# A bound on the row numbers of 8192 indirect gathers

## The chip, the cores and the metric

The kernel runs on one core of one Trainium2 chip. The metric is the time of one execution on the device, in microseconds (us), as the median of the runs. Times inside the kernel come from one execution taken by the hardware profiler.

## What is computed

The reference takes `x` of 16 batches x 512 positions x 128 features. A graph layer comes first (layer norm, two matrix products with batch norms between, added back to `x`). The second part is an attention whose keys and values are looked up in a table, and it is where the time goes:

```python
kv_scores, indices = _pk(x, Wq_pk, pk_keys)          # 16 best of 128 x 128 pairs, for each position and head
ind = indices + offsets[None, None, :, None]         # head h starts at row h * 16384
k = jnp.einsum('bnhk,bnhkd->bnhd', kv_scores, keys_table[ind])
v = jnp.einsum('bnhk,bnhkd->bnhd', kv_scores, values_table[ind])
sim = jnp.einsum('bihd,bjhd->bhij', q, k)            # then causal softmax, times v, times Wo
```

The two tables have 8 x 16384 = 131072 rows of 128 floats each. For each of 16 x 512 positions and 8 heads, 16 rows of both tables are fetched and summed with the softmaxed scores as weights.

## The kernel before, in words

The keys and the values are laid side by side in one table in HBM, `table`, of 131072 rows of 256 floats (1 KB). The positions are cut into 64 tiles of 128, one position per partition. A unit is one tile and one head, so there are 64 x 8 = 512 units. After the graph layer (some 175 us) all engines go through the units:

- VectorE (DVE) finds the 16 best pairs of a unit, four units ahead, and writes the 16 row numbers of each position to `row_index` (line 753, `index_ready`). The number is formed from two halves of 7 bits and the head: the halves give 0 to 16383, and 16384 times the head is added.
- GpSimd (POOL), lines 267 to 277, loops over the 64 tiles (line 267), and in that over the 8 heads, written out. For a unit it waits until the row numbers are there (line 271) and until the unit whose buffer it takes has been summed (line 273; `RING` = 4 buffers), and then issues 16 indirect gathers (line 275, `TOPK` = 16). Lines 270 to 273 belong to this: a register sum for the number that is waited for, and the two waits. Each gather takes column `k` of the row numbers, one number for each of 128 partitions, and fetches 128 rows of 1 KB into `rows`, which is a view of the buffer `big`. It counts up `rows_in[h]` when it has landed.
- PE sums rows 8 to 15 of a unit with diagonal weight matrices (line 533), DVE sums rows 0 to 7 (line 769); both wait for `rows_in[h]`.
- ScalarE (ACT), PE and DVE turn the sums to keys and values, do the attention of the unit before, and add the output projection. SyncE (SP) loads `x` and stores the results.

The order of the gathers is the order of the two loops. Nothing else is issued from POOL in this stage. Lines 257 and 266 (fills) and 260 and 264 (selects that make a unit matrix and a causal mask) run on POOL at the start, and four small fills of constants ahead of them (line 899).

Of the kernel before, what the change touches and what calls it, by code (L numbers as in the profile page):

```python
# [23 lines left out]
HEADS = 8  # L24
# [12 lines left out]
NUM_KV = NUM_KEYS * NUM_KEYS  # L37
# [39 lines left out]
def build(nc, x, adj, vecs, w1t, w2t, wqpk_t, keys_t, wq, table, wo, out):  # L77
# [6 lines left out]
    with ExitStack() as ctx:  # L84
        def sb(name, shape, dt=f32):
            return ctx.enter_context(nc.sbuf_tensor(name, shape, dt))
# [70 lines left out]
        row_index = sb("row_index", [P, HEADS, TOPK], u32)  # L157
# [97 lines left out]
        @block.gpsimd  # L255
        def _(pool):
            pool.memset(ident[:, :], 0.0).then_inc(consts_made, 1)
            pool.memset(causal[:, :], 0.0).then_inc(mask_made, 1)
            pool.wait_ge(consts_made, 1)
            pool.affine_select(out=ident[:, :], in_=ident[:, :], compare_op=ALU.not_equal, fill=1.0, base=0,  # L260
                               pattern=[[-1, P]], channel_multiplier=1).then_inc(consts_made, 1)
            pool.wait_ge(mask_made, 1)

            pool.affine_select(out=causal[:, :], in_=causal[:, :], compare_op=ALU.is_ge, fill=MASKED, base=0,
                               pattern=[[-1, P]], channel_multiplier=1).then_inc(mask_made, 1)
            pool.memset(gnn_out[:, BATCH * TILES * P:], 0.0).then_inc(memsets_made, 1)
            with pool.Fori(0, BATCH * TILES) as t:
                for h in range(HEADS):
                    s = t * HEADS + h
                    pool.wait_ge(index_ready, s + 1)  # L270
                    pool.sem_inc(pool_gate, 1)  # L271
                    pool.wait_ge(combined, s + 1)
                    pool.sem_inc(pool_gate, 1)  # L273
                    for k in range(TOPK):
                        pool.indirect_dma_start(  # L275
                            out=rows[:, h % RING, k, :], out_offset=None, in_=table,
                            in_offset=bass.IndirectOffsetOnAxis(ap=row_index[:, h, k:k + 1], axis=0)
                        ).then_inc(rows_in[h], 16)


# [623 lines left out]
```

## Time and profile before

| | |
|---|---|
| Median of 2 runs | 10464.33 us (10463.76 to 10464.89) |
| Span of the profiled execution, first to last instruction | 10462.4 us |
| Busy: POOL, DVE, PE, ACT | 7753.1, 6454.3, 5536.9, 2910.8 us |
| Gathers of line 275 | 8192, the first at 184.8 us, the last at 10430.8 us |
| Granted TensorE clock, mean | 0.703 |

The span is the time from the first to the last instruction of the profiled execution; the runs' median is 1.9 us above it, and no other time of that execution is given. An engine's busy time leaves out register, branch and semaphore instructions; these stand in the chain of work as POOLq, POOL's sequencer. For a gather, POOL is busy while it writes the descriptors, and the transfer itself comes behind. A gather reads 128 rows of 1 KB; the gathers' queue is q0. The chain of work that ended last is followed back from the last instruction; "issue" in it is time in which an engine waited for nothing that the profile shows. Where the chain comes to a sequencer's instruction in the middle of a gather, it shows that gather cut short.

### The profile page before, as it was taken

Reading aid. Unit: us, or ns where it says so; the run is one execution under the profiler, and the core shown is the slowest. Engines: PE = TensorE matmul, PEld = TensorE weight load, DVE = VectorE, ACT = ScalarE, POOL = GpSimd, SP = SyncE. Lnnn points to the kernel's source line nnn. Section 1 sums busy time; section 2 is a strip of 40 time slices with the busy share of each in tenths; the row PEclk is TensorE's granted clock in tenths of the full one; section 3 lists DMA queues with packets and bytes.
Section 4 is the critical chain, followed back from the end, with each engine's and each line's share of the span. In section 5 each row is a group of like instructions: output and inputs, shape, how many; then the busy total and the mean of one; then the engine's idle time right before and its main releaser. Section 6 shows DMA issues by size and latency. Waiting matters only on the chain.

```text
span 10462.4 us, 92615 instructions
## 1 busy us (share of the span) xinstructions
PE 5536.9 (53%) x18140; PEld 3953.8 (38%) x18140; DVE 6454.3 (62%) x31083; ACT 2910.8 (28%) x9670; POOL 7753.1 (74%) x8201
## 2 busy tenths in 40 slices
PE   6455554555555455554555545555455554545555
PEld 3343333333433333333333333333333333333333
DVE  5666666666666666666666666666666666666666
ACT  3222222222222222222222222222222222222222
POOL 2777777777777777777777777777777777777776
PEclk8676776767667677676767767667676776767667
DMA  2333333333333333333333333333333333333333
GB/s 61 106 107 107 106 107 106 106 107 106 106 106 106 107 106 106 107 106 106 106 106 106 107 106 107 106 106 107 106 106 107 106 107 106 106 107 106 107 106 95
DMA packets 422512, 1096.62 MB, mean 105 GB/s; under 512 B 133680, under 2 KB 158896, under 8 KB 421808
## 3 DMA queue, kind: packets, MB, share of 16 engines
q0 software_dynamic: 393216, 1074.27, 36.0%
q1 hardware_dynamic: 28560, 15.15, 0.5%
q8 instruction: 175, 2.87, 0.1%
q14 instruction: 401, 3.28, 0.1%
q10 hardware_dynamic: 160, 1.05, 0.0%
HBM read 1085.74 MB, written 4.19 MB: 104 GB/s over the span
## 4 chain that ended last, share of the span: by engine, by line
POOL 73%; issue 24%; PE 1%; DVE 1%; POOLq 0%; ACT 0%; DMA 0%; DVEq 0%; ACTq 0%; another core or an unknown queue 0%
POOL big L275 73%; PE bank L473 0%; PE bank L500 0%; PE bank L484 0%; POOLq L270 0%; DMA keys_sb<-keys_t 0%; DVE bank L769 0%; POOLq L273 0%; POOLq L271 0%; PE bank L447 0%; ACT big L323 0%; PE bank L455 0%; PE bank L547 0%; DVE h_stats L645 0%; PE bank L533 0%
## 5 line engine op out<-in xcount | busy, mean ns | idle before, releaser
L275 POOL DMA_INDIRECT big<-table,row_index x8192 | 7751.9, 946 | 2677.9 <-issue 2677.3
L533 PE MATMUL bank<-big,diags 128*128 128x256 f32 x8192 | 2903.6, 516 | 1762.2 <-DMA big<-table,row_index 1695.9
L533 PEld LDWEIGHTS bank<-big,diags 128*128 128x128 f32 x8192 | 2125.1, 270 | 2392.4 <-issue 1804.6
L843 DVE TENSOR_TENSOR bank<-bank,causal 128x128 f32<-128x128 f32 x512 | 153.4, 300 | 3263.2 <-PE bank L547 3263.2
L769 DVE SCALAR_TENSOR_TENSOR bank<-big,weight,bank 128x256 f32<-128x256 f32 x3072 | 1505.0, 490 | 107.9
L366 ACT ACTIVATE diags<-ident,weight 128x128 f32<-128x128 f32 x4104 | 1348.5, 390 | 38.3 <-issue 38.3
L407 ACT ACTIVATE probs<-bank,neg_max 128x512 f32<-128x512 f32 (+3 forms) x512 | 269.8, 527 | 3729.5 <-DVE neg_max L846 3729.5
L558 PE MATMUL bank<-ident,probs 128*128 128x128 f32 x1280 | 285.5, 327 | 1445.1 <-DVE probs L838 1444.8
L581 PE MATMUL bank<-ident,k_now 128*128 128x128 f32 x512 | 215.4, 421 | 1524.5 <-ACT v_store L426 1524.5
L558 PEld LDWEIGHTS bank<-ident,probs 128*128 128x128 f32 x1280 | 153.7, 154 | 1665.6 <-DVE probs L838 1665.6
L581 PEld LDWEIGHTS bank<-ident,k_now 128*128 128x128 f32 x512 | 85.2, 166 | 1810.6 <-ACT v_store L426 1810.6
L419 ACT ACTIVATE probs_t<-bank 128x512 f32<-128x512 f32 (+3 forms) x512 | 223.6, 437 | 1821.9 <-PE bank L558 1821.9
L567 PE MATMUL bank<-probs_t,v_store 128*128 128x128 f32 x2560 | 602.0, 389 | 39.5 <-ACT probs_t L419 24.1
L362 ACT ACTIVATE sum_exp<-cand,neg_best 128x54 f32<-128x54 f32 x516 | 175.6, 340 | 1578.6 <-DVE neg_best L719 1578.6
L547 PE MATMUL bank<-k_store,q_t 128*128 128x512 f32 (+3 forms) x1024 | 598.1, 684 | 4.2 <-ACT q_t L435 3.7
L567 PEld LDWEIGHTS bank<-probs_t,v_store 128*128 128x128 f32 x2560 | 487.6, 274 | 247.5 <-ACT probs_t L419 247.5
L513 PE MATMUL bank<-fold,x_t 128*128 128x256 f32 x1034 | 430.8, 510 | 13.4 <-ACT scores L357 13.1
L563 PE MATMUL bank<-kv_part,ident 128*128 128x256 f32 x1024 | 373.1, 452 | 0.0
L547 PEld LDWEIGHTS bank<-k_store,q_t 128*128 128x128 f32 x1024 | 336.3, 330 | 96.0 <-ACT q_t L435 7.6
L711 DVE TENSOR_TENSOR cand<-top 128x16 f32<-128x16 f32 (+3 forms) x2580 | 285.8, 176 | 17.7
L588 PE MATMUL bank<-wo_sb,att_t 128*128 128x128 f32 x1024 | 289.5, 380 | 5.9 <-ACT att_t L430 5.9
L582 PE MATMUL bank<-x_t,wq_sb 128*128 128x128 f32 x1024 | 281.4, 371 | 0.0
(120 smaller groups left out, 7714.3 us busy)
## 6 DMA issues: line engine op xcount, KB each, us to landing
big<-table,row_index POOLq DMA_INDIRECT x8192, 2.7
x_in<-x SPq DMA_DIRECT2D x67, 64.0 KB, 2.2
v_store<-x SPq DMA_DIRECT2D x16, 256.0 KB, 2.7
out<-result SPq DMA_DIRECT2D x64, 64.0 KB, 2.0
k_store<-adj SPq DMA_DIRECT2D x1, 1024.0 KB, 10.9
diags<-wqpk_t ACTq DMA_DIRECT2D x1, 512.0 KB, 7.6
keys_sb<-keys_t ACTq DMA_DIRECT2D x1, 512.0 KB, 10.0
wq_sb<-wq SPq DMA_DIRECT2D x1, 512.0 KB, 3.7
```

The costliest lines, as they stand in the source:

```text
L275: pool.indirect_dma_start(out=rows[:, h % RING, k, :], out_offset=None, in_=table, in_offset=bass.IndirectOffsetOnAxis(ap=row_index[:, h, ...
L366: one = act.activation(diags[:, j, k, :], ident[:, :], ACT.Copy, scale=weight[:, h, DVE_ROWS + k:DVE_ROWS + k + 1])
L513: mm(ps_scores[:, 0:2 * NUM_KEYS], x2_t[:, j, :], fold[:, h, :, :].rearrange("p s k -> p (s k)"), start=True, stop=True).then_inc(scores_m ...
L533: mm(ps_kv[:, 0:2 * P], diags[:, c % 2, k, :], rows[:, (c % HEADS) % RING, DVE_ROWS + k, :], start=(k == 0), stop=False)
L547: mm(ps_sim[:, 0:(tp + 1) * P], q_t[:, jp, :], k_store[:, hp, 0:(tp + 1) * P], start=True, stop=True).then_inc(sim_ready, 1)
L558: last = nc.tensor.transpose(ps_probs_t[:, m * P:(m + 1) * P], probs[:, m * P:(m + 1) * P], ident[:, :])
L563: mm(ps_kv[:, 0:2 * P], ident[:, :], kv_part[:, :], start=False, stop=True).then_inc(combined, 1)
L567: last = mm(ps_att[:, 0:P], v_store[:, hp, m, :], probs_t[:, m * P:(m + 1) * P], start=(m == 0), stop=(m == tp))
L581: nc.tensor.transpose(ps_turn[:, 0:P], k_now[:, :], ident[:, :])
L588: last = mm(ps_y[:, 0:P], att_t[:, :], wo_sb[:, hp, :], start=(hp == 0), stop=(hp == HEADS - 1))
L711: own.add(v.tensor_tensor(out=cand[:, :, at:at + n * m].rearrange("p q (i j) -> p q i j", i=n), in0=top[:, :, 0, i0:i0 + n].unsqueeze(3).t ...
L769: own.add(v.scalar_tensor_tensor(out=ps_part[:, 0:2 * P], in0=rows[:, r, k, :], scalar=weight[:, h, k:k + 1], in1=ps_part[:, 0:2 * P], op0 ...
```

## The change

Each gather is given a bound for its row numbers and told to leave out a row whose number is above the bound, without an error. Before, it had no bound, and out-of-range numbers were to be an error. The bound is 8 x 16384 - 1 = 131071.

```diff
                         pool.indirect_dma_start(
                             out=rows[:, h % RING, k, :], out_offset=None, in_=table,
-                            in_offset=bass.IndirectOffsetOnAxis(ap=row_index[:, h, k:k + 1], axis=0)
+                            in_offset=bass.IndirectOffsetOnAxis(ap=row_index[:, h, k:k + 1], axis=0),
+                            bounds_check=HEADS * NUM_KV - 1, oob_is_err=False
                         ).then_inc(rows_in[h], 16)
```

In the program that is built from it, the bound stands in a register of POOL, and a register move puts the constant there anew ahead of each gather: 128 moves in the loop's body, 8192 in an execution. The gather names that register, and its error flag is off. No instruction of any engine changes its place, and behind line 276 every line number is one higher than before.

## Rows read from the trace of the kernel before

**Rows 1.** The page's head and its part 1: busy time by engine.
```profile
span 10462.4 us, 92615 instructions
...
PE 5536.9 (53%) x18140; PEld 3953.8 (38%) x18140; DVE 6454.3 (62%) x31083; ACT 2910.8 (28%) x9670; POOL 7753.1 (74%) x8201
```

**Rows 2.** The chain of work that ended last, shares of the span.
```profile
POOL 73%; issue 24%; PE 1%; DVE 1%; POOLq 0%; ACT 0%; DMA 0%; DVEq 0%; ACTq 0%; another core or an unknown queue 0%
```

**Rows 3.** The view of line 275: durations (ns), who waited for it, landing.
```profile
L275 POOL DMA_INDIRECT big<-table,row_index x8192: 942/946/1205, 184.8 to 10430.8; - x200
...
  PE bank L533: 1695.9, 481
...
DMA to landing us min/median/max: 2.6/2.7/3.8
```

**Rows 4.** The chain over a head's end: start us, us, what.
```profile
4909.92 0.95 POOL big L275
4910.86 0.30 issue
4911.17 0.95 POOL big L275
...
4912.14 0.03 POOLq L270
...
4912.21 0.02 POOLq L271
...
4912.31 0.02 POOLq L273
4912.33 0.09 issue
4912.42 0.94 POOL big L275
...
4913.66 0.95 POOL big L275
```

**Rows 5.** The chain over a jump back of the loop.
```profile
968.90 0.95 POOL big L275
...
969.93 0.05 POOLq L267
...
970.15 0.06 POOL big L275
...
970.35 0.02 POOLq L273
970.36 1.04 issue
971.40 0.94 POOL big L275
```

**Rows 6.** The chain at the first gather of the kernel.
```profile
183.60 0.19 DVE row_index L753
...
183.90 0.02 POOLq L273
183.92 0.89 issue
184.81 1.10 POOL big L275
```

**Rows 7.** Groups by line on POOL: busy us, mean ns of one, idle before.
```profile
L260 POOL TENSOR_SCALAR_AFFINE_SELECT ident<-ident 128x128 f32<-128x128 f32 x1 | 0.3, 283 | 0.1
...
L257 POOL MEMSET ident<- 128x128 f32 x1 | 0.2, 204 | 0.3 <-POOLq L899 0.3
...
L899 POOL MEMSET const-uint8-127<- 128x1 uint8 x1 | 0.1, 119 | 0.0
```

**Rows 8.** A stretch of 2000 us (busy us, clock, DMA share, GB/s), and the gathers' queue.
```profile
4200.00:6200.00 2000.00, 1045.66 (x3462) 753.30 (x3462) 1235.31 (x5969) 554.83 (x1865) 1512.94 (x1600) 0.70 0.37 106
...
q0 software_dynamic: 393216, 1074.27, 36.0%
```

## The prediction

> **What bounds the kernel now.** I read the busy time of the engines first. POOL stands at 74% of the span, ahead of DVE's 62% and PE's 53% [rows 1]; that alone names no bound. The chain of work that ended last does: POOL holds 73% of it and "issue", time in which an engine waited for nothing that the profile shows, 24% [rows 2]. Together that is 97%, and the view of one line says what it is: 8192 gathers of line 275, each 946 ns in the median, the first starting at 184.8 us and the last at 10430.8 [rows 3]. So one gather starts every (10430.8 - 184.8) / 8191 = 1.2509 us, and the span is 184.8 + 8191 x 1.2509 + 31.6 us of tail after the last start = 10462.4 [rows 1, 3].
>
> Then I asked what lies in those 1.25 us, since the change touches both parts. In order of time the chain shows 0.95 of gather and 0.30 of issue, over and over [rows 4]. At 4912.14 a head ends, and POOL's sequencer has a register sum (line 270) and two waits (271, 273) to go through; yet the next gather starts 1.25 us after the one before, as everywhere else. At 969.93 the loop jumps back, which adds a branch, and the starts are still at 968.90, 970.15 and 971.40 [rows 5]. Sequencer work between two gathers therefore costs nothing so far. The start of the stage tells why: there the wait of line 273 is over at 183.92, and the first gather begins only 0.89 us later [rows 6]. From the sequencer to the first sign of a gather it takes 0.89 us, and in the steady state line 273 stands only 0.09 us ahead of a gather [rows 4]; that gather must have been sent off before, and the sequencer is one gather ahead of the cores that write the descriptors. Those cores work without a pause, 1.25 us per gather, and they are the bound.
>
> Nothing else is near. In a stretch of 2000 us in the middle, DVE is busy for 1235, PE for 1046, and the DMA engines for a share of 0.37; the gathers' queue takes 36.0% of the 16 engines over the span [rows 8]. PE waits for the gathered rows 481 times, 1695.9 us in all or 3.5 us a time [rows 3]: the consumers wait for POOL, not POOL for them. Whatever one gather gains or loses goes into the time 8192 times: 25.5 ns per gather are 209 us, 2% of the time, which is about what a measurement of this kernel can tell from no change.
>
> **The change part by part.**
>
> The rows moved. The largest row number that the kernel can form is 7 x 16384 + 16383 = 131071, and the bound is 8 x 16384 - 1 = 131071, so no row is beyond it. No descriptor is left out, and the 393216 packets and 1074.27 MB of the gathers' queue [rows 8] stay. Gain from skipping: nothing.
>
> The register move. The bound is a constant that is put into a POOL register ahead of every gather, 8192 times. The trace shows no move; the nearest row is the register sum of line 270, 0.03 us [rows 4]. On the path it would be 8192 x 0.03 = 246 us. What hides it is that the sequencer is a gather ahead. Counted with the 0.89 us of rows 6, at a head's end line 273 is over at 4912.33, its gather could begin at 4913.22, and it begins at 4913.66: 0.44 us to spare. At the jump back line 273 is over at 970.36 (its row starts where the issue of 1.04 us follows), the gather could begin at 971.25, and begins at 971.40: 0.15 us to spare [rows 4, 5, 6]. Only the one move ahead of the first gather of a head or an iteration comes behind those waits, and 0.03 us fits into either. Inside a head there is one move between two gathers and more than 0.44 us to spare. Taken: 0. If that cover were gone: 246 us.
>
> The bound itself, in the code that writes the descriptors. No row of before shows a gather with a bound, so I bound it from both sides by the nearest rows on the same engine [rows 7]. POOL's select of line 260 compares 128x128 positions and fills in 283 ns; a plain fill of the same tile takes 204 (line 257). A compare over 128 rows of 128 thus costs 79 ns. A list of 128 row numbers, one per partition, is 1/128 of that if it is compared as wide as a tile: 79 / 128 = 0.6 ns, or 5 us over the kernel. If the numbers are compared one after the other, 128 steps cost 79 ns, or 647 us. If the list is gone through in a pass of its own, the nearest row is a 128x1 fill, 119 ns, or 975 us; pass and steps together are 198 ns, 1622 us. I take 0.6 ns, and say why: 946 ns for 128 rows is 7.4 ns a row, in which the number is read and an address worked out anyway, so that a compare has its operand at hand, and the nearest row for an operation over a list that is at hand is the wide one. It is a choice and not a measurement: the ends lie at 0.6 and 198 ns.
>
> A rule of the Trainium skill stands on each side here; neither enters the sum. The page "DMA: Bandwidth & Descriptors", section "Anatomy of one DMA - SWDGE (gpsimd) path", calls descriptor generation small and lets one emit many before their cost shows; the trace disagrees about its weight (946 ns of every 1251 are the gather's span on POOL and nothing covers them), but by the rule a compare would drown in it and the time stay at 10464. The page "GPSIMD Engine Reference", section "Performance pitfalls for Q7 kernels", speaks against the change: loop bodies that compare and then select took 2.03 cycles an element, 1.03 when unrolled twice. With that page's 1.2 GHz, and if one row number is one element, my estimate from it is 110 to 217 ns a gather, and the time 11,364 to 12,238. No row here shows such a loop.
>
> The error that goes. Before, a gather could report a row number as an error; after, it can't. If that took a step at the end of every gather, it lies in the 0.30 us between gathers. The nearest rows for one step of that kind are the branch at 969.93, 0.05 us [rows 5], and from one wait to the next, 4912.21 to 4912.31, 0.10 us [rows 4]; they give -410 and -819 us. No row speaks for such a step, and with no bound there was nothing to report on. Taken: 0. A gain of this size would pass through, since PE's wait of 3.5 us per unit of 16 gathers is 0.22 us per gather.
>
> Sum: 10462.4 + 5 (compare) + 0 (move) + 0 (error) = 10467 for the span. The runs' median, 10464.3, is 1.9 above the span of the profiled execution, so the time is 10,469.
>
> **The rivals.**
>
> Slower, by the compare row by row. Place: inside each gather on POOL, whose 946 ns would grow. Price: 79 to 198 ns, so 11,111 (steps), 11,439 (a pass), 12,086 (both). It decides from 25.5 ns on. For it: 7.4 ns a row is long, which looks like row-by-row work, and skipping single rows makes the number of descriptors a thing to be counted. Against it: a compare needs no new operand. The compare loops that the Trainium skill's "GPSIMD Engine Reference" prices (section "Performance pitfalls for Q7 kernels", above) would land in this rival, near or a little beyond its upper end.
>
> Slower, by the move. Place: between two gathers; price 246 us, time 10,710. Against it: sum, branch and two waits together do not shift a start [rows 4, 5].
>
> Faster, because the error step was there. Place: the 0.30 us between gathers; price -410 to -819 us, time 10,054 to 9,645. Against it: these 0.30 us stand at the same size whatever the sequencer does, and nothing in the profile names an error.
>
> The change does nothing: if the gather of before already compares with some largest value, only the value differs, and the time is 10,464. This ends where the forecast does.
>
> **How the numbers follow.** Forecast, the compare is at hand or was always there: 0.45. Compare row by row or in a pass: 0.36. Move on the path: 0.04. Error step gone: 0.15. So faster by over 2%: 0.15; within 2%: 0.45; slower: 0.36 + 0.04 = 0.40. The range goes from the milder faster case, 10,054, to the dearest row-by-row case, 12,086; I leave out about 0.07 below and 0.08 above. Cases of both signs hold more than half of the chance, so the likeliest one's own range is to be given too: 10,455 to 10,560, the latter at 11 ns a gather.
>
> **What would show it.** Right: the gather of line 275 stays at 946 ns within some 10 ns, its starts 1.25 us apart inside a head, at a head's end and at the jump back, the queue at 393216 packets, and the chain at 73% POOL. Wrong by the compare: the gather's own span grows by 79 ns or more and the 0.30 us stay. Wrong by the move: the 946 ns stay and the 0.30 us grow. Wrong by the error: the 0.30 us shrink. Fewer packets would mean that rows are skipped after all.

## The result, and the profile after

The median went from 10464.33 to 10900.26 us. The ratio is 1.0417 with a 95% interval of 1.040 to 1.0434: slower, by 435.9 us, which is 53.2 ns for each of the 8192 gathers. The profiled execution's span is 10897.1 us, 3.2 below the median.

The page of the kernel after: its head, its part 1, the gathers' queue and the shares of the chain:

```profile
span 10897.1 us, 100807 instructions
...
PE 5572.9 (51%) x18140; PEld 3977.5 (37%) x18140; DVE 6453.2 (59%) x31083; ACT 2913.4 (27%) x9670; POOL 8185.7 (75%) x8201
...
q0 software_dynamic: 393216, 1074.27, 34.3%
...
POOL 74%; issue 22%; POOLq 3%; PE 1%; DVE 0%; ACT 0%; DMA 0%; DVEq 0%; ACTq 0%
```

POOL is busy for 8185.7 us where it was 7753.1 [rows 1], 432.6 more. The rest of the engines did the same work in the same time, PE and DVE to within 1%. The instruction count rose by 8192, the register moves. The gathers' queue carried the same packets and bytes as before [rows 8]: no row was left out. The chain is as it was [rows 2], but that the moves stand in it as 3% POOLq.

The view of line 275 after (durations in ns, then the first and the last start) puts the loss in one place:

```profile
L275 POOLq MOVE  x8192: 29/29/38, 183.1 to 10848.5; - x200
L275 POOL DMA_INDIRECT big<-table,row_index x8192: 994/998/1255, 184.0 to 10864.4; - x200
...
  issue: 2679.0, 8192
...
  PE bank L534: 2109.3, 497
```

The median gather takes 998 ns and not 946 [rows 3]. For POOL's idle time the line of the kernel before, from part 5 of its page, gives busy us, mean ns and idle us:

```profile
L275 POOL DMA_INDIRECT big<-table,row_index x8192 | 7751.9, 946 | 2677.9 <-issue 2677.3
```

POOL is idle for 2679.0 us after and was for 2677.9 before. Some 182 us of either lie ahead of the first gather, so the gaps between gathers are 0.30 us in both kernels. So the whole loss is inside the gathers' own span, and none in the gaps. From the first start to the last, one gather starts every (10864.4 - 184.0) / 8191 = 1.3039 us, 53.0 ns more than before. PE waits for the rows for 2109.3 us where it was 1695.9 [rows 3]: it took the loss as a longer wait.

The chain after at a head's end, the same place of the sequencer's program as [rows 4], and at a jump back, as [rows 5]:

```profile
5026.27 0.99 POOL big L275
5027.27 0.02 issue
5027.29 0.03 POOLq L275
5027.32 0.25 issue
5027.57 1.00 POOL big L275
...
5028.59 0.03 POOLq L270
...
5028.77 0.02 POOLq L273
5028.78 0.07 issue
5028.85 0.03 POOLq L275
5028.88 0.99 POOL big L275
...
5030.17 1.00 POOL big L275
```

```profile
5006.73 1.00 POOL big L275
...
5007.81 0.05 POOLq L267
...
5008.03 0.06 POOL big L275
...
5008.32 0.03 POOLq L275
5008.35 0.70 issue
...
5009.33 1.00 POOL big L275
```

The move (POOLq L275, 0.03 us) lies in the old 0.30 us, which keep their size: 0.02 + 0.03 + 0.25. The starts are 1.30 us apart inside a head, at its end, and over the jump (5006.73, 5008.03, 5009.33). The chain shows 3% POOLq because it runs through the move, which is not the same as a cost.

The moves also show where the sequencer stands, since there is one for each gather. At the start of the stage the chain after reads:

```profile
183.12 0.03 POOLq L275
...
188.64 0.03 POOLq L275
188.67 0.51 issue
189.18 0.03 POOLq L275
...
191.88 0.04 POOLq L270
...
194.29 0.03 POOLq L275
194.32 0.25 issue
194.57 0.99 POOL big L275
195.57 0.03 issue
195.59 0.03 POOLq L275
```

Until 194.3 us one move follows the other every 0.54 us; at 191.88 the register sum of the second head stands there, so 16 gathers have been sent off in 8.8 us, while POOL has begun 6 (the seventh starts at 191.97). After that the moves fall in step with the gathers, 1.30 us apart. The last move is at 10848.5 and the last gather at 10864.4: 15.9 us, or 12 gathers. The sequencer runs 12 gathers ahead and could send one every 0.54 us, where one every 1.30 us is taken. The moves are hidden by far.

The lead was there in the kernel before. Its view of the second wait, line 273, shows durations (ns), then the first and the last start:

```profile
L273 POOLq EVENT_SEMAPHORE  x512: 17/17/17, 183.9 to 10396.7; - x171
```

The last of these waits belongs to the last head, whose 16 gathers run up to the last start at 10430.8 [rows 3]; its first gather starts 15 x 1.2509 us earlier, at 10412.0. That is 15.3 us, or 12 gathers, behind the wait. Once that lead is reached, a row of the sequencer in the chain thus stands beside a gather some 12 earlier than the one that it is for.

### The profile page after: what moved, and what is told of

Same layout as the page of the kernel before. It is cut to its first block, busy times and chain, and to the rows that moved or that the text cites. A ratio compares the mean times of both kernels' runs of the same rounds, so it can differ in the third digit from the quotient of the medians.

```text
span 10897.1 us, 100807 instructions
## 1 busy us (share of the span) xinstructions
PE 5572.9 (51%) x18140; PEld 3977.5 (37%) x18140; DVE 6453.2 (59%) x31083; ACT 2913.4 (27%) x9670; POOL 8185.7 (75%) x8201
## 3 DMA queue, kind: packets, MB, share of 16 engines
q0 software_dynamic: 393216, 1074.27, 34.3%
## 4 chain that ended last, share of the span: by engine, by line
POOL 74%; issue 22%; POOLq 3%; PE 1%; DVE 0%; ACT 0%; DMA 0%; DVEq 0%; ACTq 0%
POOL big L275 74%; POOLq L275 2%; PE bank L474 0%; PE bank L501 0%; PE bank L485 0%; POOLq L270 0%; DMA keys_sb<-keys_t 0%; POOLq L271 0%; POOLq L273 0%; PE bank L448 0%; ACT big L324 0%; PE bank L456 0%; DVE h_stats L646 0%; DVE v_store L635 0%; POOLq L267 0%
## 5 line engine op out<-in xcount | busy, mean ns | idle before, releaser
L275 POOL DMA_INDIRECT big<-table,row_index x8192 | 8184.5, 999 | 2679.0 <-issue 2679.0
L534 PE MATMUL bank<-big,diags 128*128 128x256 f32 x8192 | 2917.7, 518 | 2159.4 <-DMA big<-table,row_index 2109.3
```

The costliest lines, as they stand in the source:

```text
L275: pool.indirect_dma_start(out=rows[:, h % RING, k, :], out_offset=None, in_=table, in_offset=bass.IndirectOffsetOnAxis(ap=row_index[:, h, ...
L534: mm(ps_kv[:, 0:2 * P], diags[:, c % 2, k, :], rows[:, (c % HEADS) % RING, DVE_ROWS + k, :], start=(k == 0), stop=False)
```

## The experiments

After the result the theory was: the bound costs some 53 ns inside each gather, in the work that POOL does for it, whatever is then done with a row that is beyond it; the move and the error flag cost nothing. The rivals: the way of leaving rows out without an error costs, the moves cost, or the rows are compared one after the other.

**The bound, with the error kept** (`e1_bound_err`).

```diff
-                            bounds_check=HEADS * NUM_KV - 1, oob_is_err=False
+                            bounds_check=HEADS * NUM_KV - 1, oob_is_err=True
```

> The gather has the bound, but a row beyond it is an error again. Theory (the compare with the bound inside the gather costs 53 ns, whatever is done with a row beyond it): gather 999 ns, time 10900 us, as with the change. Rival 1 (it is the leaving-out without an error that costs): gather 946 ns, time 10464. Rival 2 (the error report costs too): more than 1005 ns and more than 10950 us.

Measured: 11004.41 us, 1.0515 times the kernel before, interval 1.0497 to 1.0533. The view of the line:

```profile
L275 POOL DMA_INDIRECT big<-table,row_index x8192: 1007/1012/1238, 186.3 to 10971.3; - x200
```

The gather takes 1012 ns, 14 more than with rows left out silently, and this is 104.2 us over the kernel after, 12.7 ns a gather. Leaving rows out without an error is thus not what costs (rival 1 falls): with a bound, it is the cheaper of the two modes. The theory held for the 53 ns and missed these 14; rival 2 is right that the report costs, once there is a bound.

**No bound, the error flag off** (`e2_flag_only`).

```diff
-                            in_offset=bass.IndirectOffsetOnAxis(ap=row_index[:, h, k:k + 1], axis=0)
+                            in_offset=bass.IndirectOffsetOnAxis(ap=row_index[:, h, k:k + 1], axis=0),
+                            oob_is_err=False
```

> No bound, but the error flag off. Theory (the bound costs, the flag nothing): gather 946 ns, time 10464 us as before. Rival 1 (the mode without an error costs): gather 999 ns, time 10900. Rival 3 of the prediction (an error step was in the gathers of before): the time falls by 410 us or more, to 10054 or less, or at least the gather or its 0.30 us get shorter.

Measured: 10464.72 us, ratio 1.0, interval 0.999 to 1.0009.

```profile
L275 POOL DMA_INDIRECT big<-table,row_index x8192: 942/946/1195, 184.8 to 10429.0; - x200
```

The same 942/946 as before [rows 3]. The flag by itself does nothing, and no step that this flag governs stood in the gathers of before.

**One move in place of 8192** (`e3_one_move`).

```diff
+            bound = pool.to_reg(HEADS * NUM_KV - 1)
             with pool.Fori(0, BATCH * TILES) as t:
...
-                            bounds_check=HEADS * NUM_KV - 1, oob_is_err=False
+                            bounds_check=bound, oob_is_err=False
```

> The bound and the skipping as with the change, but the register is loaded once ahead of the loop instead of 8192 times. Theory (the moves are hidden, as the sequencer runs 12 gathers ahead): gather 999 ns, time 10900 us, no change. Rival (the move's 29 ns are on the path): 8192 x 0.029 = 238 us less, 10662; if the moves were all of it: 10464.

Measured: 10898.66 us, 1.0415 times before, interval 1.0398 to 1.0432, against 1.0417 for the kernel after.

```profile
L276 POOL DMA_INDIRECT big<-table,row_index x8192: 994/998/1257, 185.5 to 10864.9; - x200
```

The same 994/998 without a move in the loop. The moves cost nothing, as predicted.

**Fewer rows in a gather, without and with the bound** (`e5_rows64_free`, `e6_rows64_bound`, `e5_rows32_free`, `e6_rows32_bound`). The edit for 64 rows; the bounded ones carry the arguments of the change as well:

```diff
-                            out=rows[:, h % RING, k, :], out_offset=None, in_=table,
-                            in_offset=bass.IndirectOffsetOnAxis(ap=row_index[:, h, k:k + 1], axis=0)
+                            out=rows[0:64, h % RING, k, :], out_offset=None, in_=table,
+                            in_offset=bass.IndirectOffsetOnAxis(ap=row_index[0:64, h, k:k + 1], axis=0)
```

> Each gather fetches 64 rows instead of 128 (partitions 0 to 63 only, the rest of the rows keeps old data), no bound. It is the base for the next run: if the cost of a gather is all per row its span halves to 473 ns, if it is all fixed it stays at 946.

> 64 rows a gather (the rest keeps old data), with the bound and the skipping as in the change. Against the same without a bound: row by row (53 ns for 128 rows is 0.41 ns a row) the gather is 26 ns longer; a fixed piece of work per gather: 53 ns longer; only the wide compare that the prediction took: 0.6 ns.

> 32 rows a gather (the rest keeps old data), no bound: the base for the next run, and a third point for the cost per row of a gather without a bound.

> 32 rows a gather (the rest keeps old data), with the bound and the skipping. Against the same without a bound: row by row 13 ns longer; fixed 53 ns longer; a fixed and a per-row part: a line through this, 64 and 128 rows gives both.

Measured, one run each: 10125.2 and 10439.67 us with 64 rows, 9829.65 and 10175.25 with 32. The views of the line, in this order, of 64 rows free, 64 bounded, 32 free and 32 bounded:

```profile
L275 POOL DMA_INDIRECT big<-table,row_index x8192: 899/903/1106, 188.3 to 10091.2; - x200
```
```profile
L275 POOL DMA_INDIRECT big<-table,row_index x8192: 938/942/1195, 185.8 to 10407.0; - x200
```
```profile
L275 POOL DMA_INDIRECT big<-table,row_index x8192: 862/867/1109, 186.1 to 9796.0; - x200
```
```profile
L275 POOL DMA_INDIRECT big<-table,row_index x8192: 907/911/1167, 185.1 to 10142.1; - x200
```

| rows in a gather | median gather, no bound | with bound | difference | from the times, per gather |
|---|---|---|---|---|
| 32 | 867 ns | 911 ns | 44 ns | 345.6 / 8192 = 42.2 ns |
| 64 | 903 ns | 942 ns | 39 ns | 314.5 / 8192 = 38.4 ns |
| 128 | 946 ns | 998 ns | 52 ns | 435.9 / 8192 = 53.2 ns |

Row by row would have been 13, 26 and 53 ns: refuted, since a quarter of the rows pays four fifths of the price. A fixed piece of exactly 53 ns is not it either. What the three points show is a piece of some 40 ns that is there at 32 and at 64 rows alike, and at 128 rows some 10 ns more; as 64 rows pay less than 32, no line goes through them, and what makes the last 10 ns is open. The bases tell something of their own: from 32 to 128 rows a gather without a bound grows by 79 ns, 0.8 ns a row, and at 32 rows it still takes 867.

**Rows that are left out** (`e7_half_skipped`, `e8_half_each`). The bounds:

```diff
-                            bounds_check=HEADS * NUM_KV - 1, oob_is_err=False
+                            bounds_check=HEADS // 2 * NUM_KV - 1, oob_is_err=False
```
```diff
-                            bounds_check=HEADS * NUM_KV - 1, oob_is_err=False
+                            bounds_check=h * NUM_KV + NUM_KV // 2 - 1, oob_is_err=False
```

> Bound at half the table, 65535: heads 0 to 3 keep all rows, heads 4 to 7 lose all of theirs (their buffers keep older rows), so both kinds of gather stand in one trace. The gathers' queue should move 537 MB. If a row left out saves its price in a gather (from 946 ns at 128 and 867 ns at 32 rows: 0.8 ns a row), the gathers of heads 4 to 7 take some 900 ns beside 998 and the time is near 10500 us. If the code goes through all rows anyway: 998 ns in both, 10900. If leaving out is a slower way of its own: over 1050 ns in heads 4 to 7, over 11100.

> A bound for each head in the middle of that head's rows, so that in every gather some of the 128 rows are left out, about half (their buffers keep older rows). If a row left out saves 0.8 ns: 64 x 0.8 = 51 ns less than 998, 947 ns, near 10480 us. If the code goes through all rows anyway: 998 ns and 10900. If mixed gathers need a row-by-row way (the rival of the prediction): 79 ns or more on top of 998, over 11550.

Measured, one run each: 10896.48 and 10899.21 us, both at the time of the kernel after (10900.26), and the gathers 994/998 in both. From the first of the two, a head's time with all rows fetched and one with all rows left out (the columns as in [rows 8]), and its queue:

```profile
5062.60:5083.40 20.80, 9.45 (x31) 6.64 (x29) 11.21 (x52) 6.51 (x17) 15.95 (x16) 0.66 0.37 107
```
```profile
5125.10:5146.00 20.90, 10.36 (x37) 7.62 (x36) 12.51 (x63) 5.15 (x19) 15.97 (x17) 0.66 0.02 0
```
```profile
q0 software_dynamic: 393216, 539.49, 18.0%
```

From 107 GB/s to 0, and POOL's busy time is the same, 15.95 and 15.97 us. The rows are really left out, half the bytes are gone, and a gather costs what it did. Mixed gathers, as in the second run (528.07 MB), are no dearer. In these runs the time of a bounded gather does not depend on what the comparison finds, nor on how many bytes move.

The number of packets stays at 393216, but it is no count of rows: it is 48 a gather here, and 32 a gather with 64 rows and with 32 (262144 in all four runs above). The packets step up where the last 10 ns do; whether the two hang together no run shows. What became of the rows is seen from the sizes, on the pages of the kernel before and of the first run:

```profile
DMA packets 422512, 1096.62 MB, mean 105 GB/s; under 512 B 133680, under 2 KB 158896, under 8 KB 421808
```
```profile
DMA packets 422513, 561.85 MB, mean 52 GB/s; under 512 B 264752, under 2 KB 289968, under 8 KB 421808
```

131072 more packets are under 512 B, 32 for each of the 4096 gathers that left out all rows. And the queue's 539.49 MB are more than the rows fetched: these are 4096 x 128 KB, or 536.87 MB, and 0.53 MB went beside the rows before as well (1074.27 - 1073.74). The 2.09 MB left over are 4 bytes for each of the 524288 rows left out. So a row that is left out is not taken out of the queue: a transfer of 4 bytes stands in its place. This fits POOL's unchanged time.

None of these runs points to a version that beats the kernel before: the parts of the change that are free, the flag and the moves, bring nothing.

## Why the prediction was right and wrong

- **What bounds the kernel** held. The loss per gather came through to the time in full: 53.0 ns x 8191 = 434 us between the first and the last start, of 434.7 us between the spans. The tail after the last start (32.7 us, before 31.6) changed little.
- **"The rows moved"** held: same packets, same bytes. That fewer packets would show rows being left out was wrong as a sign to look for: where rows were left out, the bytes fell and the packets stayed, as small ones.
- **"The register move"** held, at 0 us: with one move in place of 8192 the ratio is 1.0415 against 1.0417. The reason was mis-sized: the sequencer is not one gather ahead but 12, as the kernel before already showed, and the 0.44 and 0.15 us to spare were far too small. They were read between a wait and the gather beside it in the chain, which is another gather than the one that the wait is for. The 0.89 us from the last wait to the first gather are no measure of the steady state.
- **"The error that goes"** held at 0 us, and the faster rival fell with it: the flag alone gives 946 ns and a ratio of 1.0. The rival by which the change does nothing fell to the 52 ns.
- **"The bound itself" is the step that failed.** It was taken at 0.6 ns, for a compare as wide as a tile, within ends of 0.6 and 198 ns; it measured 52 ns in the gather's span and 53 in the time. The reason given for the low end, 946 ns / 128 = 7.4 ns a row in which a compare would have its operand at hand, was wrong: a row costs 0.8 ns, and the better part of a gather doesn't depend on the rows. An average over the rows was read as a price per row. For the same reason the row-by-row rival, which came out on the right side, had the wrong mechanism in its first form: a price of 0.41 ns a row for 128 rows would have been 13 ns at 32, and 44 were measured. Its form as a pass of its own, 119 ns, is not refuted as a mechanism, but was priced more than twice too high. What it named right is the place, the gather's own span on POOL, and the unchanged 0.30 us.
- The likeliest case, within 2%, did not come; the slower side, held at 0.40, did. That 10,900 lies inside the range is in good part luck: the range went from 10,054 to 12,086 to take in cases that did not come, and the prices nearest to it were 10,710, by the move, and 11,111, by steps. The 52 ns lie between the sign for "right" (within some 10 ns) and the one for "wrong by the compare" (79 ns or more).
- On the pages of the Trainium skill: "DMA: Bandwidth & Descriptors", section "Anatomy of one DMA - SWDGE (gpsimd) path", is borne out in that many descriptors cost little (79 ns for 96 more rows), and not in what was drawn from it, that an added step would drown. From the Trainium skill's "GPSIMD Engine Reference", section "Performance pitfalls for Q7 kernels", came the estimate of 110 to 217 ns for one loop step per row; the runs show 52 ns, of which some 40 are there at 32 rows too, so the loop it prices is not what is seen here.

What stays open is what the 40 ns are. The bound comes in by a register, and a gather with a bound that isn't in a register was not tried; so whether the time goes into fetching the bound, or into a second pass of fixed length, is not settled.

## What to carry to other kernels

Where gathers issued from POOL set the pace, count them and not their rows: here a gather of 32 rows cost 867 ns of POOL's time and one of 128 rows 946, so any fixed extra is paid in full by each gather. A bound that is never reached is not free (52 ns a gather here), and rows left out save transfers but no time on POOL; put a bound where it is needed for the data, and leave it off where the numbers are in range by construction. Before an average duration is split into a price per element, change the number of elements once.

## What the runs showed of the hardware that was not expected

- A gather's span on POOL was 867, 903 and 946 ns for 32, 64 and 128 rows of 1 KB: mostly a fixed piece.
- POOL's sequencer ran 12 gathers ahead of the gathers' spans, before and after, and with the moves sent one gather every 0.54 us until it had that lead.
- A bound with the error on cost more (1012 ns) than a bound with rows left out silently (998 ns), while the error flag without a bound cost nothing (946 ns).
- A gather that left out all of its 128 rows took as long as one that fetched them, and left as many packets, with 4 bytes in the place of each row of 1 KB.
